# Indirect DMAs of GpSimd issued singly between its arithmetic, in a fused attention and expert kernel

## The chip, the cores and the metric

The kernel runs on one core of one Trainium2 chip. The metric is the device time of one execution in microseconds (us); lower is better. All inputs and outputs lie in the chip's memory (HBM) as f32.

## The reference

One transformer block over 32 batches of 256 tokens, 128 wide. Each batch has six modulation vectors. Attention has 16 heads of 8, with normalised queries and keys and a gate per head; the second half is a layer of 32 experts of which each token takes two.

```python
mod = (silu(c) @ wmod).reshape(32, 6, 1, 128)     # sa, ca, ga, sb, cb, gb
h = layernorm(x) * (1 + ca) + sa
q, gate = split(h @ Wq + bq); k = h @ Wk + bk; v = h @ Wv + bv
q, k = rmsnorm(q, qn_w), rmsnorm(k, kn_w)         # per head, 8 wide
attn = softmax(q @ k.T / sqrt(8))
x = x + ga * (((attn @ v) * sigmoid(gate)) @ Wo + bo)
h = layernorm(x) * (1 + cb) + sb
rw = softmax(h @ router_w.T)                      # 32 experts
vals, idx = top_k(rw, 2)
out = sum over the 2 experts e of a token: (h * w_e) @ W_e
x = x + gb * out
```

## The kernel before

**Batches as a pipeline.** The program is written out as steps, s = 0 to 39, and in step s nine batches are at work at once, each at another stage: b0 is batch s, b1 batch s-1, and so on to b8, batch s-8. Steps 0 to 34 are attention steps, 35 to 39 drain steps, and 13 turns with the last experts and combinations follow. Each engine has its own `attention_step`, in which the order of its operations is written by hand; semaphores join the engines. A wait at the head of an engine's program holds everything behind it on that engine.

**What a batch passes through.** Layer norm and the QKV product (TensorE, `misc`, L1910); `norm_qk` (GpSimd, L777, operation in L781), which waits for `rstd` of VectorE (`norms_newton_c`, L1313) and feeds TensorE's `transpose_qk`; a split of queries and keys into three bf16 parts, of which ScalarE makes the first two and GpSimd the third (`low_part`, L790, operation in L794); the parts go through DRAM (`q_d`, `k_d`) and come back per half of the heads as `q_aug` and `k_aug` (SP, L608 to L626). `scores_q` (TensorE, L1937) and `max_head` (VectorE, L1397) find each row's maximum, GpSimd splits it in two (`max_lead`, `max_lead_wide`, `max_rest`, L797 to L814), scores are taken again (L1972), ScalarE makes the exponentials (`exp_head`, L1089) and `probs_v` (TensorE, L1986) multiplies them with V, four times a batch; ScalarE copies each result out (`out_transposed`, L1095). Then output product and residual, the second layer norm (`scale_ln2`, L838, and `shift_ln2`, L842, operation in L847, on GpSimd), and the router: `less_largest` (GpSimd, L851, operations in L855 and L856) takes the largest logit off, ScalarE makes the exponentials `elg` (`router_exp`, L1141), and `chosen` (L864) and `chosen_ranks` (L873) help to find a row for each token and expert (`slot`).

**Scatter and gather.** The last two batches are computed with all experts. For batches 0 to 29 the tokens are scattered in DRAM by expert: `scatter(b, k)` (L899, DMA in L906) is one indirect DMA of GpSimd that writes 128 token rows of `h2` into `xs_d`; k = 0 to 3 are the two token blocks for the two experts. Batch n is scattered with k = 0, 1, 2 in step n+6 and with k = 3 in step n+7. Expert groups, four units of 128 rows each, run in steps 16 to 34 and in the end; `ys_sb` (ScalarE, L1151) copies their result out of PSUM, and it is stored in `ys_d`. `gather(n, ks)` (L909, DMA in L921) reads the rows of a batch back, one indirect DMA per k, and VectorE combines them. One batch is gathered per step in steps 25 to 34 (`gather_in`, L925); the other twenty are gathered in the drain steps and after them, four DMAs a batch in a row. That makes 120 scatters and 120 gathers.

**What sets the order around the change.** All indirect DMAs go through GpSimd's instruction stream and one software queue, in the order in which they stand. `shift_ln2` of a batch waits until the scatters of two batches earlier have landed (they read the same `h2` buffer); `less_largest` waits until `elg` of the batch before is done; `norm_qk` is the last operation of GpSimd's step and also waits for TensorE's transposes of the batch before. GpSimd's `scale_wo` (L826, operation in L831) waits for little and stands once in each step from 4 to 34, so it serves as a mark of the steps.

Of the kernel before, what the change touches and what calls it, by code (L numbers as in the profile page):

```python
# [60 lines left out]
FB = 4  # L61
# [25 lines left out]
def chunk_of(n):  # L87

    return next(k for k in CHUNKS if k.lo <= n < k.hi)
# [52 lines left out]
def groups_until(g, i):  # L142

    return (g - i + XB - 1) // XB


def combined_in(s):

    return COMBINED_IN.get(s, [])
# [71 lines left out]
def build(nc, x, Wq, bq, Wk, bk, Wv, bv, Wo, bo, qn_w, kn_w, router_w, expert_w, c_in, wmod, out):  # L221
# [10 lines left out]
    def sem(name):  # L232
        return ctx.enter_context(nc.semaphore(name))
# [4 lines left out]
    with ctx:  # L238
# [203 lines left out]
        scat = [sem(f"scat{i}") for i in range(2)]  # L442
# [7 lines left out]
        yg_ld = [sem(f"yg_ld{i}") for i in range(FB)]  # L450
# [11 lines left out]
        def wait(eng, s, n):  # L462

            if isinstance(n, int) and n <= 0:
                return
            eng.wait_ge(s, n)
# [52 lines left out]
        def past_first(task, b):  # L519

            if b is not None and not (isinstance(b.n, int) and b.n == 0):
                task(b)
# [204 lines left out]
        def _(gp):  # L727
# [61 lines left out]
            @of_batch  # L789
            def low_part(b):  # L790
                wait(gp, mid_d, b.n + 1)
                wait(gp, parts_st, 64 * b.n)
                gp.nop(nofuse=True)
                nc.gpsimd.tensor_tensor(parts[:, :, 2], rest[:], parts[:, :, 1], ALU.subtract).then_inc(lo_d, 1)  # L794

            @of_batch
            def max_lead(b):  # L797

                wait(gp, mx_d, H * (b.n + 1))
                gp.nop(nofuse=True)  # L800
                nc.gpsimd.tensor_copy(mlead[:], negmax[:]).then_inc(mlead_d, 1)
# [14 lines left out]
            @of_batch  # L816
            def x_plus_bias(b):

                wait(gp, xo_ld[b.par], 32 * (b.nth + 1))
                wait(gp, x1_done, b.n)  # L820
                gp.nop(nofuse=True)
                nc.gpsimd.tensor_tensor(xga[:], x_o[:, b.par], mod_o[:, b.par, 1:2, :].broadcast_to([P, TB, P]),
                                        ALU.add).then_inc(xga_d, 1)

            @of_batch
            def scale_wo(b):  # L826

                wait(gp, xo_ld[b.par], 32 * (b.nth + 1))
                wait(gp, wo_ps, b.n - 1)
                gp.nop(nofuse=True)  # L830
                nc.gpsimd.tensor_tensor(wo_b[:, b.par], wo[:], mod_o[:, b.par, 0, :], ALU.mult).then_inc(wob_d, 1)  # L831
# [9 lines left out]
            @of_batch  # L841
            def shift_ln2(b):  # L842
                wait(gp, h2a_d, b.n + 1)
                wait(gp, scat[b.par], 64 * min(b.nth, (NS + 1 - b.par) // 2))
                wait(gp, h2T_ps, b.n - 1)
                gp.nop(nofuse=True)
                nc.gpsimd.tensor_tensor(h2[:, b.par], h2a[:], mod_o[:, b.par, 2:3, :].broadcast_to([P, TB, P]),  # L847
                                        ALU.add).then_inc(h2_d, 1)

            @of_batch  # L850
            def less_largest(b):  # L851
                wait(gp, top_d, b.n + 1)
                wait(gp, elg_d, b.n)
                gp.nop(nofuse=True)
                nc.gpsimd.tensor_tensor(dlg[:, :, 0:E], lg[:], top[:, :, 0:1].broadcast_to([P, TB, E]), ALU.subtract).then_inc(dlg_d, 1)  # L855
                nc.gpsimd.tensor_tensor(dlg[:, :, E:E + TOPK], top[:, :, 0:TOPK], top[:, :, 0:1].broadcast_to([P, TB, TOPK]),  # L856
                                ALU.subtract).then_inc(dlg_d, 1)
# [9 lines left out]
            @of_sparse  # L867
            def chosen_ranks(b):
                wait(gp, rk_d, b.n + 1)
                wait(gp, oh_d, b.n + 1)  # L870
                wait(gp, slot_d, b.n)
                gp.nop(nofuse=True)
                nc.gpsimd.tensor_tensor(ohr[:].rearrange("p j t e -> p j (t e)"), oh[:].rearrange("p j t e -> p j (t e)"),  # L873
                                rk[:].rearrange("p t e -> p (t e)").unsqueeze(1).broadcast_to([P, TOPK, TB * E]),
                                ALU.mult).then_inc(ohr_d, 1)

            @of_sparse
            def keep_index(b):
                wait(gp, topi_d, b.n + 1)
                gp.nop(nofuse=True)  # L880
                nc.gpsimd.tensor_copy(idx_all[:, bass.ts(b.n, TOPK * TB)].rearrange("p (j t) -> p j t", t=TB),
                                      topi[:, :, 0:TOPK].rearrange("p t j -> p j t")).then_inc(idxa_d, 1)

            @of_batch
            def keep_weights(b):
                wait(gp, rsum_d, b.n + 1)
                gp.nop(nofuse=True)
                nc.gpsimd.tensor_tensor(p_all[:, bass.ts(b.n, TOPK * TB)].rearrange("p (j t) -> p j t", t=TB),
                                        elg[:, :, E:E + TOPK].rearrange("p t j -> p j t"),
                                        rsum[:].unsqueeze(1).broadcast_to([P, TOPK, TB]), ALU.mult).then_inc(p_d, 1)  # L890

            @of_sparse
            def keep_slot(b):
                wait(gp, slot_d, b.n + 1)
                gp.nop(nofuse=True)
                nc.gpsimd.tensor_copy(slot_all[:, bass.ts(b.n, TOPK * TB)], slot[:, b.par]).then_inc(slota_d, 1)

            @of_sparse
            def scatter(b, k):  # L899

                chunk = chunk_of(b.n)
                if chunk.c >= SETS and b.n == chunk.lo and k == 0:
                    gp.wait_ge(xsT_ps, CHUNKS[chunk.c - SETS].base + CHUNKS[chunk.c - SETS].groups)
                wait(gp, slot_d, b.n + 1)
                gp.nop(nofuse=True)
                nc.gpsimd.indirect_dma_start(xs_d[chunk.set], bass.IndirectOffsetOnAxis(ap=slot[:, b.par, k:k + 1], axis=0),  # L906
                                             h2[:, b.par, k % TB, :], None).then_inc(scat[b.par], 16)

            def gather(n, ks):  # L909

                chunk = chunk_of(n)
                if n == chunk.lo and ks[0] == 0:
                    gp.wait_ge(look, 4 * (chunk.c + 1))
                    for i in range(YB):
                        gp.wait_ge(yt_st[i], 16 * groups_until(chunk.base + chunk.groups, i))
                if ks[0] == 0:
                    wait(gp, mix_d, MIX * (n - FB) + 2 * TB)
                gp.nop(nofuse=True)
                for k in ks:
                    pair = n * TOPK * TB + k  # L920
                    nc.gpsimd.indirect_dma_start(  # L921
                        yg[:, n % FB, k, :], None, ys_d[chunk.c],
                        bass.IndirectOffsetOnAxis(ap=gidx[:, pair:pair + 1], axis=0)).then_inc(yg_ld[n % FB], 16)

            def gather_in(s, *ks):  # L925

                for n in combined_in(s):
                    gather(n, ks)

            def attention_step(s, ahead, b0, b1, b2, b3, b4, b5, b6, b7, b8):  # L930

                gather_in(s, 0, 1)
                scatter(b7, 3)
                x_plus_bias(b4)
                scale_wo(b4)
                copy_v(b2)
                keep_slot(b7)
                past_first(scale_wqkv, b0)
                low_part(b1)
                gather_in(s, 2)  # L940
                chosen(b6)
                scale_ln2(b5)
                keep_index(b6)
                chosen_ranks(b6)
                shift_ln2(b5)
                max_lead(b2)
                max_lead_wide(b2)
                max_rest(b2)
                gather_in(s, 3)
                scatter(b6, 0)  # L950
                scatter(b6, 1)
                keep_weights(b8)
                scatter(b6, 2)
                less_largest(b6)
                norm_qk(b0, 0)
                norm_qk(b0, 1)

            def drain_step(s, ahead, b0, b1, b2, b3, b4, b5, b6, b7, b8):

                if s == DRAIN:  # L960
                    scatter(b7, 3)
                for k in range(TOPK * TB):
                    scatter(b6, k)
                gather_in(s, 0, 1, 2, 3)
# [11 lines left out]
            for n in range(COMBINED, NS):  # L976
                gather(n, range(TOPK * TB))
# [1294 lines left out]
```

## Time and profile before

| | |
|---|---|
| median of three timed executions | 832.31 us (837.1, 832.31, 829.86) |
| span of the profiled execution, first to last instruction | 977.1 us |
| mean granted TensorE clock in it | 0.886 |
| busy: TensorE matmul, VectorE, ScalarE, GpSimd | 77%, 69%, 58%, 52% of the span |
| DMA traffic in the span | 141.70 MB, 145 GB/s |

The profiled execution is one of its own, beside the three timed ones. Its span is known, what lies around the span in the program's own time isn't. All rows of the trace are in microseconds of this span, single operations also in nanoseconds. TensorE is PE, with its weight loads PEld; VectorE is DVE, ScalarE ACT, GpSimd POOL, and SP is the engine whose queue carries most plain DMAs. In a row, `out<-in` are the program's names of what an operation writes and reads, L906 is the line, and "idle before" names what ended the idle time ahead of it: an operation, a DMA, "issue" where nothing is shown that it waited for, or "remote" where the releaser isn't found in the trace.

### The profile page before, as it was taken

What the parts mean: (1) busy time and instruction counts of PE and PEld (TensorE: products, weight loads), DVE (VectorE), ACT (ScalarE), POOL (GpSimd) and SP (SyncE); (2) the same over time, 40 slices, a digit from 0 to 9 for tenths busy, and PEclk for the clock granted to TensorE, in tenths of its full rate; (3) what the DMA queues carried; (4) which work ended last, traced back from release to release, by engine and by line L of the source; (5) the groups of instructions that cost most, each with busy time, mean ns of one, the idle gap of its engine ahead of it and who ended that gap; (6) DMA issues with size and microseconds to landing.
All of it is one profiled execution on the core that took longest, in us unless ns stands there. A gap on an engine that the chain in (4) does not pass through costs nothing.

```text
span 977.1 us, 23375 instructions
## 1 busy us (share of the span) xinstructions
PE 751.6 (77%) x6334; PEld 512.0 (52%) x6334; DVE 676.2 (69%) x2015; ACT 564.5 (58%) x1300; POOL 507.0 (52%) x846
## 2 busy tenths in 40 slices
PE   4668988988888889998889788887988762524765
PEld 1234655545554566665666555564655551514665
DVE  4757878878786878788888687788876252611556
ACT  3156877776775778877778676676666522512100
POOL 5112455566654555555556666676665535273253
PEclk8579999999997999999999999999898765766888
DMA  2555545466444567767566666665554433754632
GB/s 66 146 146 142 117 115 148 120 150 151 123 115 122 152 168 183 179 175 181 158 179 177 178 161 172 162 167 152 152 154 122 128 108 86 211 154 133 183 81 81
DMA packets 178001, 141.70 MB, mean 145 GB/s; under 512 B 19540, under 2 KB 162612, under 8 KB 177876
## 3 DMA queue, kind: packets, MB, share of 16 engines
q1 hardware_dynamic: 122804, 99.54, 39.8%
q10 hardware_dynamic: 47392, 24.92, 8.8%
q0 software_dynamic: 7680, 15.74, 5.8%
q8 instruction: 57, 0.93, 0.5%
q14 instruction: 68, 0.56, 0.2%
HBM read 81.77 MB, written 57.80 MB: 143 GB/s over the span
## 4 chain that ended last, share of the span: by engine, by line
PE 39%; DVE 15%; issue 14%; DMA 9%; another core or an unknown queue 9%; SPq 7%; ACT 5%; POOL 1%; ACTq 0%; DVEq 0%; POOLq 0%
PE mx_ps L1937 10%; PE st_ps L1972 7%; PE o_ps L1986 6%; DVE negmax L1397 5%; DMA k_aug<-k_d 4%; DMA k_d<-parts 4%; PE st_ps L2132 3%; SPq L650 2%; PE misc L1995 2%; PE misc L1910 2%; SPq L602 2%; ACT pr L1089 2%; PE st_ps L2117 1%; PE misc L2029 1%
## 5 line engine op out<-in xcount | busy, mean ns | idle before, releaser
L1397 DVE TENSOR_REDUCE negmax<-mx_ps 128x2 f32<-128x512 f32 x512 | 339.0, 686 | 123.4 <-PE mx_ps L1937 68.1
L1089 ACT ACTIVATE pr<-st_ps 128x512 f32<-128x512 f32 x512 | 285.2, 599 | 77.9 <-PE st_ps L1972 71.9
L1937 PE MATMUL mx_ps<-k_aug,q_aug 126*128 126x256 bf16 x1024 | 200.1, 287 | 68.0 <-DVE negmax L1397 26.0
L1972 PE MATMUL st_ps<-q_aug,k_aug 128*128 128x256 bf16 x1024 | 190.5, 285 | 0.8 <-ACT ys_sb L1151 0.3
L1986 PE MATMUL o_ps<-pr,v_aug 128*32 128x256 f32 x2048 | 145.7, 404 | 37.4 <-issue 31.4
L921 POOL DMA_INDIRECT yg<-ys_d,gidx x120 | 117.7, 981 | 95.6 <-DVE yb L1627 42.0
L1937 PEld LDWEIGHTS mx_ps<-k_aug,q_aug 126*128 126x128 bf16 x1024 | 84.3, 100 | 158.3 <-issue 148.2
L906 POOL DMA_INDIRECT xs_d<-h,slot x120 | 120.5, 1004 | 59.2 <-DVE slot L1500 33.9
L1972 PEld LDWEIGHTS st_ps<-q_aug,k_aug 128*128 128x128 bf16 x1024 | 101.4, 105 | 30.1 <-issue 11.1
L1986 PEld LDWEIGHTS o_ps<-pr,v_aug 128*32 128x32 f32 x2048 | 57.3, 112 | 89.2 <-issue 69.5
L1095 ACT ACTIVATE oT<-o_ps 128x256 f32<-128x256 f32 x128 | 49.2, 384 | 77.7 <-remote 43.3
L781 POOL TENSOR_TENSOR qn<-qkvg,rstd 128x256 f32<-128x256 f32 x64 | 39.1, 635 | 83.3 <-DVE rstd L1313 83.3
L2117 PE MATMUL st_ps<-ident,xs_sb 128*128 128x128 f32 x248 | 41.9, 299 | 34.8 <-DMA xs_sb<-xs_d 22.0
L794 POOL TENSOR_TENSOR parts<-rest,parts 128x512 bf16<-128x512 f32 x32 | 37.1, 1158 | 52.5 <-ACT parts L1077 52.5
L1910 PE MATMUL misc<-wq_b,hT 128*128 128x400 f32 x128 | 58.5, 545 | 1.0 <-ACT hT L1028 0.9
L1151 ACT ACTIVATE ys_sb<-mx_ps 128x512 f32<-128x512 f32 x25 | 14.9, 596 | 65.7 <-remote 42.6
L2117 PEld LDWEIGHTS st_ps<-ident,xs_sb 128*128 128x128 f32 x248 | 32.2, 156 | 37.8 <-issue 37.1
L1995 PE MATMUL misc<-ident,oT 128*128 128x128 f32 x256 | 43.3, 297 | 10.9 <-ACT oT L1095 7.4
L1146 ACT ACTIVATE xsT<-st_ps 128x512 f32<-128x512 f32 x62 | 36.5, 596 | 24.2 <-PE st_ps L2117 20.1
L2132 PE MATMUL mx_ps<-we,xsT 128*128 x200 | 37.2, 347 | 13.8 <-ACT xsT L1146 9.9
L2132 PE MATMUL st_ps<-we,xsT 128*128 x296 | 42.6, 288 | 2.8 <-issue 1.4
L1366 DVE TENSOR_TENSOR qkvg<-misc,bias_p 128x400 f32<-128x400 f32 x64 | 36.0, 564 | 12.0 <-PE misc L1910 6.7
(192 smaller groups left out, 1280.3 us busy)
## 6 DMA issues: line engine op xcount, KB each, us to landing
xs_sb<-xs_d SPq DMA_DIRECT2D x248, 64.0 KB
ys_d<-ys_sb ACTq DMA_DIRECT2D x62, 256.0 KB
q_aug<-q_d SPq DMA_DIRECT2D x64, 192.0 KB
mod_o<-mod_d SPq DMA_DIRECT2D x32, 256.0 KB
bias_p<-bias_d SPq DMA_DIRECT2D x32, 200.0 KB
q_d<-parts SPq DMA_DIRECT2D x32, 192.0 KB, 2.1
k_d<-parts SPq DMA_DIRECT2D x32, 192.0 KB, 2.5
k_aug<-k_d SPq DMA_DIRECT2D x64, 96.0 KB
```

The lines of the kernel that those rows point to most:

```text
L906: nc.gpsimd.indirect_dma_start(xs_d[chunk.set], bass.IndirectOffsetOnAxis(ap=slot[:, b.par, k:k + 1], axis=0), h2[:, b.par, k % TB, :], No ...
L921: nc.gpsimd.indirect_dma_start(yg[:, n % FB, k, :], None, ys_d[chunk.c], bass.IndirectOffsetOnAxis(ap=gidx[:, pair:pair + 1], axis=0)).the ...
L1089: nc.scalar.activation(pr[:, h % PR], st_ps[score_bank(b, h)][:], ACT.Exp, scale=SCALE).then_inc(exp_d, 1)
L1095: nc.scalar.activation(oT[:, g, :], o_ps[:, 0:NT], ACT.Copy).then_inc(oT_d, 1)
L1397: v.tensor_reduce(negmax[:, :, h], mx_ps[h % 2][:], AX.X, ALU.max, negate=True).then_inc(mx_d, 1)
L1910: t_.matmul(bank[:, 0:QKVG], hT[:, t * P:(t + 1) * P], wq_b[:, b.par], start=True, stop=True).then_inc(qkv_ps, 1)
L1937: last = t_.matmul(mx_ps[h % 2][:, qc], q_aug[b.par][0:MROW, h, qc * P:(qc + 1) * P], k_aug[b.par][0:MROW, h, :], start=True, stop=True)
L1972: last = t_.matmul(st_ps[score_bank(b, h)][:, kc], k_aug[b.par][:, h, kc * P:(kc + 1) * P], q_aug[b.par][:, h, :], start=True, stop=True)
L1986: last = t_.matmul(o_ps[32 * j:32 * j + VW, 0:NT], v_aug[b.par][:, kc, h, :], pr[:, h % PR, kc, :], start=(kc == 0), stop=(kc == TB - 1))
L1995: last = t_.transpose(bank[:, g * P:(g + 1) * P], oT[:, g, qc * P:(qc + 1) * P], ident[:])
L2117: last = t_.transpose(in_bank(g)[:, k * P:(k + 1) * P], xs_sb[:, g % XB, k, :], ident[:])
L2132: last = t_.matmul(out_bank(g)[:, k * P:(k + 1) * P], xsT[g % XB][:, k * P:(k + 1) * P], we[:, bass.ds(columns[k], P)], start=True, stop=True)
```

## The change

In GpSimd's attention step each scatter and gather gets a place of its own: gathers 0 to 3 before `low_part`, before `chosen_ranks`, before `max_lead` and after `max_rest`; scatters 0 and 1 of b6 after gather 3 and after `less_largest`. The third scatter (k = 2) of a batch moves to the start of the next step, and the fourth behind `low_part`. `less_largest` now stands before scatter 1. In the first drain step both remaining scatters of the batch before are issued. A helper `behind_last`, which would wait for the landing of the indirect DMA before, is added with a parameter `alone`, False in every call, so that it adds no wait. The instructions of the other engines and their order stay as they are.

```diff
--- before.py
+++ after.py
@@ -895,9 +895,18 @@
                 gp.nop(nofuse=True)
                 nc.gpsimd.tensor_copy(slot_all[:, bass.ts(b.n, TOPK * TB)], slot[:, b.par]).then_inc(slota_d, 1)
 
+            asked = []
+
+            def behind_last():
+
+                if asked:
+                    gp.wait_ge(*asked[-1])
+
             @of_sparse
-            def scatter(b, k):
-
+            def scatter(b, k, alone=False):
+
+                if alone:
+                    behind_last()
                 chunk = chunk_of(b.n)
                 if chunk.c >= SETS and b.n == chunk.lo and k == 0:
                     gp.wait_ge(xsT_ps, CHUNKS[chunk.c - SETS].base + CHUNKS[chunk.c - SETS].groups)
@@ -905,9 +914,12 @@
                 gp.nop(nofuse=True)
                 nc.gpsimd.indirect_dma_start(xs_d[chunk.set], bass.IndirectOffsetOnAxis(ap=slot[:, b.par, k:k + 1], axis=0),
                                              h2[:, b.par, k % TB, :], None).then_inc(scat[b.par], 16)
-
-            def gather(n, ks):
-
+                asked.append((scat[b.par], 64 * b.nth + 16 * (k + 1)))
+
+            def gather(n, ks, alone=False):
+
+                if alone:
+                    behind_last()
                 chunk = chunk_of(n)
                 if n == chunk.lo and ks[0] == 0:
                     gp.wait_ge(look, 4 * (chunk.c + 1))
@@ -921,43 +933,46 @@
                     nc.gpsimd.indirect_dma_start(
                         yg[:, n % FB, k, :], None, ys_d[chunk.c],
                         bass.IndirectOffsetOnAxis(ap=gidx[:, pair:pair + 1], axis=0)).then_inc(yg_ld[n % FB], 16)
-
-            def gather_in(s, *ks):
+                    asked.append((yg_ld[n % FB], 64 * (n // FB) + 16 * (k + 1)))
+
+            def gather_in(s, *ks, alone=False):
 
                 for n in combined_in(s):
-                    gather(n, ks)
+                    gather(n, ks, alone)
 
             def attention_step(s, ahead, b0, b1, b2, b3, b4, b5, b6, b7, b8):
 
-                gather_in(s, 0, 1)
-                scatter(b7, 3)
+                scatter(b7, 2)
                 x_plus_bias(b4)
                 scale_wo(b4)
                 copy_v(b2)
                 keep_slot(b7)
                 past_first(scale_wqkv, b0)
+                gather_in(s, 0)
                 low_part(b1)
-                gather_in(s, 2)
+                scatter(b7, 3)
                 chosen(b6)
                 scale_ln2(b5)
                 keep_index(b6)
+                gather_in(s, 1)
                 chosen_ranks(b6)
                 shift_ln2(b5)
+                gather_in(s, 2)
                 max_lead(b2)
                 max_lead_wide(b2)
                 max_rest(b2)
                 gather_in(s, 3)
                 scatter(b6, 0)
+                keep_weights(b8)
+                less_largest(b6)
                 scatter(b6, 1)
-                keep_weights(b8)
-                scatter(b6, 2)
-                less_largest(b6)
                 norm_qk(b0, 0)
                 norm_qk(b0, 1)
 
             def drain_step(s, ahead, b0, b1, b2, b3, b4, b5, b6, b7, b8):
 
                 if s == DRAIN:
+                    scatter(b7, 2)
                     scatter(b7, 3)
                 for k in range(TOPK * TB):
                     scatter(b6, k)
```

From the end of one gather step of GpSimd, before the change, with the last operations of `max_rest` first, to `norm_qk`:

```order
L814 TENSOR_TENSOR msplit<-negmax,mlead 128x2x16
L921 DMA yg<-ys_d,gidx 128x128
L906 DMA xs_d<-h,slot 69632x128 x2
L888 TENSOR_TENSOR p_all<-elg,rsum 128x4
L906 DMA xs_d<-h,slot 69632x128
L855 TENSOR_TENSOR dlg<-lg,top 128x2x32
L856 TENSOR_TENSOR dlg<-top 128x2x2
L781 TENSOR_TENSOR qn<-qkvg,rstd 128x2x16x8 x2
```

The same place of GpSimd after the change, where the scatter's DMA is L915 and the gather's L933:

```order
L814 TENSOR_TENSOR msplit<-negmax,mlead 128x2x16
L933 DMA yg<-ys_d,gidx 128x128
L915 DMA xs_d<-h,slot 69632x128
L888 TENSOR_TENSOR p_all<-elg,rsum 128x4
L855 TENSOR_TENSOR dlg<-lg,top 128x2x32
L856 TENSOR_TENSOR dlg<-top 128x2x2
L915 DMA xs_d<-h,slot 69632x128
L781 TENSOR_TENSOR qn<-qkvg,rstd 128x2x16x8 x2
L915 DMA xs_d<-h,slot 69632x128
```

Scatter 1 now stands between `less_largest` (L855, L856) and `norm_qk` (L781), and the third scatter is the first row of the next step, behind `norm_qk`.

From the start of a gather step of GpSimd to `max_lead`, before the change:

```order
L921 DMA yg<-ys_d,gidx 128x128 x2
L906 DMA xs_d<-h,slot 69632x128
L822 TENSOR_TENSOR xga<-x_o,mod_o 128x256
L831 TENSOR_TENSOR wo_b<-wo,mod_o 128x128
L752 COPY v_aug<-qkvg 128x32x8
L896 CAST slot_all<-slot 128x4
L763 TENSOR_TENSOR wq_b<-wqkv,caT 128x400
L794 TENSOR_TENSOR parts<-rest,parts 128x2x256
L921 DMA yg<-ys_d,gidx 128x128
L864 TENSOR_TENSOR mask<-oh 128x64
```

The start of such a step of GpSimd after the change, as far as `shift_ln2` (L847):

```order
L915 DMA xs_d<-h,slot 69632x128
L822 TENSOR_TENSOR xga<-x_o,mod_o 128x256
...
L763 TENSOR_TENSOR wq_b<-wqkv,caT 128x400
L933 DMA yg<-ys_d,gidx 128x128
L794 TENSOR_TENSOR parts<-rest,parts 128x2x256
L915 DMA xs_d<-h,slot 69632x128
L864 TENSOR_TENSOR mask<-oh 128x64
L838 TENSOR_TENSOR h2a<-xh,mod_o 128x256
L881 CAST idx_all<-topi 128x4
L933 DMA yg<-ys_d,gidx 128x128
L873 TENSOR_TENSOR ohr<-oh,rk 128x128
L847 TENSOR_TENSOR h<-h2a,mod_o 128x256
```

The run of three indirect DMAs at the start became three single ones: gather 0 before `low_part` (L794), the fourth scatter behind it, gather 1 before `chosen_ranks` (L873); gather 2 follows `shift_ln2`.

## Rows read from the trace of the kernel before

**Rows 1.** The head of the profile's page.

```profile
span 977.1 us, 23375 instructions
```

**Rows 2.** Four stretches (start:end): length, busy us of each engine (instructions), granted clock, DMA share, GB/s.

```profile
79.80:119.80 40.00, 35.90 (x328) 22.07 (x330) 33.11 (x87) 30.31 (x72) 12.10 (x24) 0.96 0.54 129
140.60:312.80 172.20, 148.84 (x1309) 90.51 (x1307) 139.04 (x425) 121.13 (x288) 98.85 (x184) 0.93 0.52 130
337.40:515.70 178.30, 160.34 (x1503) 112.14 (x1502) 146.03 (x433) 138.21 (x321) 99.29 (x186) 0.98 0.66 172
539.80:764.10 224.30, 182.76 (x1626) 123.07 (x1626) 166.80 (x499) 146.00 (x340) 143.06 (x238) 0.93 0.60 158
```

**Rows 3.** GpSimd groups: stretches one, two, four, four, then 79.8:764.1; busy us, mean ns, idle.

```profile
L831 POOL TENSOR_TENSOR wo_b<-wo,mod_o 128x128 f32<-128x128 f32 x3 | 1.4, 456 | 0.0
...
L906 POOL DMA_INDIRECT xs_d<-h,slot x32 | 31.9, 997 | 14.1 <-DVE slot L1500 7.7 <-issue 5.2
...
L906 POOL DMA_INDIRECT xs_d<-h,slot x36 | 36.6, 1018 | 10.3 <-issue 10.3
L921 POOL DMA_INDIRECT yg<-ys_d,gidx x36 | 35.9, 998 | 9.5 <-issue 6.6 <-DVE slot L1500 1.2
...
L831 POOL TENSOR_TENSOR wo_b<-wo,mod_o 128x128 f32<-128x128 f32 x31 | 14.2, 457 | 0.0
```

**Rows 4.** A step without indirect DMA in order of time: start, us, engine, operation.

```profile
112.15 1.07 PE L1986 MATMUL o_ps<-pr,v_aug 128*32 128x256 f32 x16
...
113.78 0.37 ACT L1095 ACTIVATE oT<-o_ps 128x256 f32<-128x256 f32 x1
```

**Rows 5.** A gather step, from gather 3 to `norm_qk`, in order of time.

```profile
601.06 1.01 POOL L921 DMA_INDIRECT yg<-ys_d,gidx  x1 [0.39 <-issue]
...
601.87 1.07 PE L1986 MATMUL o_ps<-pr,v_aug 128*32 128x256 f32 x16
...
602.37 1.01 POOL L906 DMA_INDIRECT xs_d<-h,slot  x1 [0.30 <-issue]
...
605.27 0.99 POOL L906 DMA_INDIRECT xs_d<-h,slot  x1 [0.16 <-issue]
...
606.21 0.38 ACT L1095 ACTIVATE oT<-o_ps 128x256 f32<-128x256 f32 x1 [2.66 <-remote]
...
607.14 0.26 ACT L1141 ACTIVATE elg<-dlg 128x68 f32<-128x68 f32 x1
...
607.54 0.28 POOL L855 TENSOR_TENSOR dlg<-lg,top 128x64 f32<-128x64 f32 x1 [1.28 <-issue]
...
607.79 0.19 POOL L856 TENSOR_TENSOR dlg<-top 128x4 f32<-128x4 f32 x1
...
609.18 1.22 POOL L781 TENSOR_TENSOR qn<-qkvg,rstd 128x256 f32<-128x256 f32 x2 [1.20 <-DVE rstd L1313]
```

**Rows 6.** Waits: engine and operation <- what ended it: us in all, times, longest.

```profile
ACT ys_sb L1151 <- remote: 50.2, 9, 19.8
POOL mlead L801 <- DVE negmax L1397: 42.9, 30, 5.0
...
PE mx_ps L1937 <- DMA k_aug<-k_d: 25.8, 15, 8.4
```

**Rows 7.** The step with the least time from `elg` to `norm_qk`, in order of time.

```profile
557.63 0.26 ACT L1141 ACTIVATE elg<-dlg 128x68 f32<-128x68 f32 x1
...
559.00 1.22 POOL L781 TENSOR_TENSOR qn<-qkvg,rstd 128x256 f32<-128x256 f32 x2 [0.47 <-DVE rstd L1313]
```

**Rows 8.** Gather 2 and `shift_ln2` in a gather step, and the page's landing of a part.

```profile
593.71 1.02 POOL L921 DMA_INDIRECT yg<-ys_d,gidx  x1 [0.15 <-issue]
...
597.82 0.73 POOL L847 TENSOR_TENSOR h<-h2a,mod_o 128x256 f32<-128x256 f32 x1
...
k_d<-parts SPq DMA_DIRECT2D x32, 192.0 KB, 2.5
```

**Rows 9.** The page's software queue: packets, MB, share of 16 engines' span.

```profile
q0 software_dynamic: 7680, 15.74, 5.8%
```

## The prediction

> **What bounds the kernel now.** I read the span and the median of the timed runs first, then a table of four stretches by engine, then GpSimd's groups in those stretches, then one step in order of time, and the list of waits last.
>
> The profiled span is 977.1 us [rows 1]; what lies around it is not shown, so the sum below is made against the span. The three timed runs have a median of 832.31 us, 144.8 us less. Before anything is priced, the reader has to ask what the profiled execution holds that the timed ones can't.
>
> The table of stretches [rows 2] runs from the start of one `scale_wo` of GpSimd to the start of another. The first stretch has three of them and no indirect DMA: two steps, 40.0 us, 20.0 each. The second has 32 scatters at four a step: eight steps in 172.2 us, 21.5 each. The third is eight steps with expert groups besides, 178.3 us, 22.3 each. The fourth has 36 scatters and 36 gathers: nine steps in 224.3 us, 24.9 each [rows 2, 3]. GpSimd is not full in any of them: 143.06 of 224.3 us is the highest share, and one indirect DMA occupies it for about 1.0 us.
>
> What gets longer is seen in one view of a step. In a quiet step the third `probs_v` starts on TensorE at 112.15 and ScalarE copies its result at 113.78, with no idle time of its own [rows 4]. In a gather step the same `probs_v` starts at 601.87, is booked at 1.07 us, and ScalarE gets its result only at 606.21, after 2.66 us of idling, with no releaser found ("remote" on a one-core program means just that). In between GpSimd issues the fourth gather and three scatters one behind another, 0.30 us apart inside the run [rows 5]. So TensorE's results come late while indirect DMAs are issued back to back. The same sign stands in the waits of the last part, where gathers run in long rows: ScalarE waits 50.2 us for `ys_sb` in nine places, 19.8 in the longest [rows 6]. I call this the pause.
>
> One other wait matters below: TensorE waits 25.8 us in 15 places for `k_aug` [rows 6]; that load is a thing the transfers beside it can delay.
>
> **The change part by part.** The number of instructions stays: 240 indirect DMAs, the same arithmetic, no wait added (the new helper is called with its default, which waits for nothing). Three things move, in 29 steps for the scatters and 10 for the gathers.
>
> *The pause.* The run of three at the end of a gather step and the start of the next (gather 0, gather 1, scatter 3) is broken up; of gather 3 and three scatters, the pair gather 3 and scatter 0 stays adjacent. In the span's own time I price it by stretches: a gather step falls at best to a step without gathers, 24.9 - 22.3 = 2.6 us, ten times, 26; and a scatter step loses half of what it has over a quiet one, (21.5 - 20.0) / 2 = 0.75 us, 19 times, 14.3. Together 40.3 us of the span. Whether the timed runs hold the pause at all is the question. Adding up what the span has of it: between 79.8 and 764.1 us stand 31 `scale_wo` [rows 3], so 30 steps, 684.3 us against 30 x 20.0 = 600, which is 84.3 over; with the 50.2 us of ScalarE's waits 134.5 us. The timed runs are 144.8 us shorter than the span. If they held the pause, there would be nothing else of that size in the trace to leave out. So I take 0 of the 40.3 us for the timed runs, and keep both ends, -40.3 and 0, for the range.
>
> A rule of the Trainium skill speaks to that. Its page "NOTIFIC — the notification-queue block", section "7.1 Overflow: three behaviours, one of which stalls the engine", says in my words that the block which writes out a profile's records loses none inside itself but holds the producer back, so that a full path can slow an engine. By that rule the pause would belong to the profiled execution alone and the change would be worth 0 there; by the stretches taken alone it would be worth -40.3. No view here shows that block.
>
> *Scatter 1 ahead of `norm_qk`.* `less_largest` now stands before scatter 1, and `norm_qk` right behind it. In the step shown the exponential `elg` ends at 607.40 (607.14 + 0.26), `less_largest` starts 0.14 later and ends, with its second half, at 607.98; then come 0.16 of issue, as before the third scatter now, and 1.02 for the scatter: `norm_qk` could start at 609.16, 1.76 us after `elg`'s end, and starts at 609.18 now [rows 3, 5]. That costs 0. In the step with the least room `elg` ends at 557.89 and `norm_qk` starts at 559.00, 1.11 us later instead of 1.76 [rows 7]: 0.65 lost. The mean of the two is 0.33, in ten gather steps 3.3 us; the steps without gathers I put at 0. Behind `norm_qk` is queued everything of the next step on GpSimd, and TensorE's `transpose_qk` waits for it. The bounds are 0 and 0.65 in all 29 steps, 18.9 us.
>
> *Gathers 1 and 2 and scatter 3 between the arithmetic.* Each takes 1.2 us with its issue. Scatter 3 takes the place that gather 2 has now. Gather 2 falls into the idle time before `max_lead` (42.9 us in 30 places, 1.43 each) [rows 6]; gather 1 goes two operations ahead of it, where GpSimd idles less than that on average or not at all, and what it makes late is caught up in the same 1.43 as far as that reaches. `shift_ln2` waits for scatter 3 of two batches earlier. That one now starts where gather 2 started, at 593.71; a transfer of the parts lands 2.5 us from its issue by the page, so at 596.2, and `shift_ln2` starts at 597.82 [rows 8]. Cost 0; if the landing took twice that, the wait would be 0.9 us (593.71 + 5.0 - 597.82). With both gathers' 2.4 and this 0.9 against 1.43, `max_lead` could come 1.9 us late in ten steps, 19 us; I take 0, since ten scatters more would have to land twice as late as the page's transfer, and keep the 19 for the upper end.
>
> *One scatter fewer beside the loads of the heads.* The third scatter of a batch leaves GpSimd at 605.27 [rows 5], in the last part of a step, where by the order of SP the second half of the heads is loaded; it now goes out after `norm_qk`. The software queue's packets take 5.8% of 16 engines' span [rows 9]: 56.7 us for 240 transfers, 0.24 us each. In 29 steps that is 6.8 us, if the load of `k_aug` is what TensorE waits for. The other end is 0, since TensorE waits for it in 15 places only [rows 6]. I take the whole, because a step without pauses is more often set by this load.
>
> The sum: 0 + 3.3 + 0 - 6.8 = -3.5 us, so 829 us for the timed runs, and 974 for the span without the pause's share (933 with it).
>
> **The rivals.**
>
> *The pause is there in the timed runs too.* For it: the delay in the gather step begins and ends with the indirect DMAs [rows 5], and a quiet step has none [rows 4]. Against: the 144.8 us. It would give 832.3 - 40.3 = 792 us; half a pause, 812.
>
> *Slower through `norm_qk`.* One mechanism: scatter 1 delays `norm_qk` by 1.76 us minus the time from the end of `elg` to the start of `norm_qk` now, and decides as soon as that time is under 1.76 us and TensorE waits at `transpose_qk`. For it: 1.11 us in the step of rows 7. Against: 1.78 in that of rows 5. At the mean, 0.33 us in all 29 steps, with no gain at the heads' load, it is 9.6 us: 842. At 0.65, 851; with the 19 us of a late `max_lead` as the only loss, 851 too.
>
> *The change does not separate what it should.* Gather 3 and scatter 0 remain neighbours. If that pair alone brings the pause, a gather step keeps most of it, and the span falls by the 14.3 us of the scatter steps only; the timed runs stay at 829 under my forecast and become 818 under the first rival. This shifts prices, not the signs.
>
> **How the numbers follow.** A measurement here tells about 1% from no change, 8.3 us. Forecast (no pause in the timed runs, small terms only): 0.60; its own range is 820 to 836, and 0.08 of it lies beyond 1% faster. The pause in the timed runs, whole or in part: 0.26, all faster. Slower through `norm_qk`: 0.14. So faster 0.34, same 0.52, slower 0.14. For eight times in ten the range leaves out half of the 0.26 below and about half of the 0.14 above: 800 to 841.
>
> **What would show it.** Right: in the profile after, ScalarE's idle time before the third `probs_v`'s copy shrinks in steps without gathers, the fourth stretch falls from 24.9 towards 22.3 us a step, the span falls by some 40 us, and the timed median hardly moves. `norm_qk` begins up to 0.7 us later behind `elg`. Wrong: the timed median falls with the span (then the pause is in every execution), or it rises, with TensorE waiting at `transpose_qk` for `norm_qk`, or with GpSimd idle before `shift_ln2` on a landing.

## The result and the profile after

| | before | after |
|---|---|---|
| median of the timed executions | 834.70 us | 845.57 us |
| ratio of the times, 95% interval | | 1.0127 (1.0077 to 1.0176) |
| span of the profiled execution | 977.1 us; a second one 829.6 us | 845.1 us |

The changed kernel is slower by 1.3%, some 11 us. I forecast 829 us with a range of 800 to 841. The median before is of four executions, the three known ahead and a fourth of 839.1 us. Each ratio here and below is against executions of the kernel before that ran beside it and leaves out those over 1.5% above the fastest of their kernel, so it need not be the quotient of the medians shown.

The span after, 845.1 us, can't be set against the 977.1 of [rows 1]. So the kernel before was run and profiled once more, unchanged (the first experiment), and in that profile the pause is absent: its span is 829.6 us. From here on "before" means this second profile wherever a row or a sum from a trace is meant. Its stretches and those after, cut at the same `scale_wo` operations as [rows 2]; before first, then after (start:end, length, busy us of PE, PEld, DVE, ACT, POOL, granted clock, DMA share, GB/s):

```profile
80.30:118.40 38.10, 34.54 (x318) 21.45 (x317) 32.50 (x83) 29.26 (x69) 12.09 (x23) 0.96 0.55 133
137.40:288.70 151.30, 137.62 (x1318) 86.57 (x1316) 139.47 (x427) 121.87 (x289) 98.60 (x184) 1.00 0.60 149
307.50:470.00 162.50, 156.35 (x1502) 109.80 (x1501) 145.55 (x432) 138.34 (x321) 98.84 (x186) 1.00 0.72 188
492.40:684.70 192.30, 175.56 (x1674) 121.83 (x1674) 165.25 (x505) 150.21 (x348) 142.75 (x237) 0.99 0.72 186
```

```profile
80.60:119.30 38.70, 35.35 (x322) 22.07 (x320) 32.54 (x84) 29.79 (x71) 12.07 (x24) 0.96 0.54 130
137.70:294.20 156.50, 141.01 (x1316) 87.91 (x1314) 139.62 (x424) 121.09 (x288) 99.64 (x184) 0.98 0.58 143
314.10:480.40 166.30, 157.58 (x1505) 109.90 (x1504) 147.45 (x432) 138.95 (x322) 100.36 (x186) 1.00 0.71 184
500.80:694.90 194.10, 174.27 (x1672) 119.93 (x1673) 168.98 (x507) 150.66 (x347) 145.88 (x237) 1.00 0.71 183
```

A step without indirect DMAs took 19.1 us, one with scatters 18.9, with experts 20.3, with gathers 21.4; in [rows 2] they were 20.0, 21.5, 22.3 and 24.9. So of the pause hardly anything is a property of the program. After, the stretch without indirect DMAs is the same within 0.6 us, and each of the three with scatters is longer: by 5.2, 3.8 and 1.8 us. The loss lies in the steps with scatters, and mostly in those without gathers, where I had put it at 0. The two spans differ by more than the times do, 15.5 us, and 5.3 of it lie behind the last `scale_wo` (144.9 us before, 150.2 after); that part is not scatter 1's, since the kernel with scatter 1 put back (below) has 149.9 us there and is as fast as before.

One scatter step, GpSimd's operations with `elg` (ScalarE) and `rstd` (VectorE) among them, before:

```profile
465.42 0.26 ACT L1141 ACTIVATE elg<-dlg 128x68 f32<-128x68 f32 x1
465.46 0.98 POOL L906 DMA_INDIRECT xs_d<-h,slot  x1 [0.16 <-issue]
466.37 0.23 DVE L1313 SCALAR_TENSOR_TENSOR rstd<-n1b,y 128x68 f32<-128x68 f32 x1
466.48 0.30 POOL L855 TENSOR_TENSOR dlg<-lg,top 128x64 f32<-128x64 f32 x1
466.73 0.20 POOL L856 TENSOR_TENSOR dlg<-top 128x4 f32<-128x4 f32 x1
466.88 1.22 POOL L781 TENSOR_TENSOR qn<-qkvg,rstd 128x256 f32<-128x256 f32 x2
```

The same batch's step after, with TensorE's transposes (L1939) of what `norm_qk` writes:

```profile
475.06 0.25 ACT L1156 ACTIVATE elg<-dlg 128x68 f32<-128x68 f32 x1
475.44 0.34 POOL L855 TENSOR_TENSOR dlg<-lg,top 128x64 f32<-128x64 f32 x1 [1.73 <-issue]
475.75 0.21 POOL L856 TENSOR_TENSOR dlg<-top 128x4 f32<-128x4 f32 x1
476.03 0.23 DVE L1328 SCALAR_TENSOR_TENSOR rstd<-n1b,y 128x68 f32<-128x68 f32 x1
476.21 1.00 POOL L915 DMA_INDIRECT xs_d<-h,slot  x1 [0.25 <-issue]
477.23 1.23 POOL L781 TENSOR_TENSOR qn<-qkvg,rstd 128x256 f32<-128x256 f32 x2
478.51 0.42 PEld L1939 LDWEIGHTS misc<-ident,qn 128*128 128x128 f32 x4 [0.62 <-POOL qn L781]
478.51 0.66 PE L1939 MATMUL misc<-ident,qn 128*128 128x128 f32 x4 [0.34 <-POOL qn L781]
```

Before, the last scatter runs while ScalarE and VectorE still make `elg` and `rstd`; `norm_qk` starts 0.28 us behind `rstd`'s end at 466.60. After, GpSimd first idles 1.73 us for `elg` and then issues a scatter while `rstd`, done at 476.26, waits: `norm_qk` starts 0.97 us behind it, and TensorE waits for `norm_qk`. Added up over the steps, from `rstd`'s end to `norm_qk`'s start and less the 0.18 us of a step without delay, this is 2.0 us before and 15.9 after; 16 steps start it 0.97 us or more behind `rstd`. One of the 16 is late by 3.0 us, step 29, since scatter 1 itself starts late there (last section). Lateness of `low_part` and `max_lead` is added up below in the same way: from the end of the ScalarE or VectorE operation that releases them to their start, less the 0.17 and 0.13 us of a step without delay, for `max_lead` in the gather steps alone.

The list of waits says the same (us in all, times, longest us). Before:

```profile
POOL qn L781 <- DVE rstd L1313: 51.2, 14, 12.3
...
PE mx_ps L1937 <- DMA k_aug<-k_d: 29.5, 27, 9.0
...
PE misc L1924 <- POOL qn L781: 3.8, 1, 3.8
...
PE misc L2038 <- POOL mask L864: 0.2, 1, 0.2
```

After:

```profile
POOL qn L781 <- DVE rstd L1328: 54.2, 14, 12.4
POOL dlg L855 <- issue: 44.3, 28, 2.5
...
PE mx_ps L1952 <- DMA k_aug<-k_d: 28.4, 19, 8.8
...
PE misc L1939 <- POOL qn L781: 10.4, 14, 3.4
```

The idle time moved from a place where it is free to one where it costs: `less_largest` (L855) now idles 44.3 us in 28 steps, where before it idled 0.9 us in all, and 14 times TensorE waits for `norm_qk`, where before it did once. The wait for `k_aug`, on which a term of the prediction hangs, is nearly the same.

### The profile page after: what moved, and what is told of

Read it like the earlier page. It is cut to its first block and busy times, and to the rows that moved or that the text cites. A ratio compares the mean times of both kernels' runs of the same rounds, so it can differ in the third digit from the quotient of the medians.

```text
span 845.1 us, 23375 instructions
## 1 busy us (share of the span) xinstructions
PE 712.3 (84%) x6334; PEld 488.1 (58%) x6334; DVE 679.7 (80%) x2015; ACT 566.1 (67%) x1300; POOL 512.8 (61%) x846
## 5 line engine op out<-in xcount | busy, mean ns | idle before, releaser
L1952 PE MATMUL mx_ps<-k_aug,q_aug 126*128 126x256 bf16 x1024 | 190.8, 279 | 53.1 <-DMA k_aug<-k_d 28.4
L1987 PE MATMUL st_ps<-q_aug,k_aug 128*128 128x256 bf16 x1024 | 181.3, 274 | 0.5 <-DMA q_aug<-mrows 0.4
L915 POOL DMA_INDIRECT xs_d<-h,slot x120 | 122.0, 1017 | 51.8 <-issue 25.7
L933 POOL DMA_INDIRECT yg<-ys_d,gidx x120 | 119.5, 996 | 43.3 <-issue 28.2
L2001 PE MATMUL o_ps<-pr,v_aug 128*32 128x256 f32 x2048 | 138.4, 388 | 3.0 <-ACT oT L1110 2.5
L1987 PEld LDWEIGHTS st_ps<-q_aug,k_aug 128*128 128x128 bf16 x1024 | 97.8, 100 | 24.6 <-issue 8.8
L2001 PEld LDWEIGHTS o_ps<-pr,v_aug 128*32 128x32 f32 x2048 | 54.8, 109 | 52.2 <-issue 31.1
L781 POOL TENSOR_TENSOR qn<-qkvg,rstd 128x256 f32<-128x256 f32 x64 | 39.2, 638 | 54.7 <-DVE rstd L1328 54.2
L1110 ACT ACTIVATE oT<-o_ps 128x256 f32<-128x256 f32 x128 | 48.8, 381 | 24.7 <-PE o_ps L2001 24.5
L794 POOL TENSOR_TENSOR parts<-rest,parts 128x512 bf16<-128x512 f32 x32 | 37.0, 1158 | 27.4 <-ACT parts L1092 27.3
L2147 PE MATMUL mx_ps<-we,xsT 128*128 x200 | 35.0, 334 | 15.0 <-ACT xsT L1161 14.4
L2147 PEld LDWEIGHTS st_ps<-we,xsT 128*128 128x128 f32 x296 | 35.9, 191 | 11.2 <-issue 11.1
L2147 PEld LDWEIGHTS mx_ps<-we,xsT 128*128 128x128 f32 x200 | 31.5, 242 | 18.2 <-issue 18.0
L2010 PE MATMUL misc<-ident,oT 128*128 128x128 f32 x256 | 39.1, 276 | 2.9 <-DVE table L1560 2.4
```

What stands on the lines that cost most here:

```text
L781: nc.gpsimd.tensor_tensor(qn[:, t].rearrange("p (k d h) -> p k h d", k=2, h=H), qkvg[:, b.par, t, 0:2 * P].rearrange("p (k h d) -> p k h d ...
L933: nc.gpsimd.indirect_dma_start(yg[:, n % FB, k, :], None, ys_d[chunk.c], bass.IndirectOffsetOnAxis(ap=gidx[:, pair:pair + 1], axis=0)).the ...
L1110: nc.scalar.activation(oT[:, g, :], o_ps[:, 0:NT], ACT.Copy).then_inc(oT_d, 1)
L1952: last = t_.matmul(mx_ps[h % 2][:, qc], q_aug[b.par][0:MROW, h, qc * P:(qc + 1) * P], k_aug[b.par][0:MROW, h, :], start=True, stop=True)
L1987: last = t_.matmul(st_ps[score_bank(b, h)][:, kc], k_aug[b.par][:, h, kc * P:(kc + 1) * P], q_aug[b.par][:, h, :], start=True, stop=True)
L2001: last = t_.matmul(o_ps[32 * j:32 * j + VW, 0:NT], v_aug[b.par][:, kc, h, :], pr[:, h % PR, kc, :], start=(kc == 0), stop=(kc == TB - 1))
```

## The experiments

Three theories of the loss stood. **A**: the scatter between `less_largest` and `norm_qk` makes `norm_qk` late. **B**: the gathers in the middle of the step make `max_lead` late. **C**: the third and fourth scatter, moved to the next step, delay what follows there.

**The kernel before again.** No edit.

> The kernel before, unchanged, run once more. Time: 1.00 of before, within 0.5% either way. Its profile decides on the pause: if the pause belongs to this program whenever it is profiled, the span is again some 975 us while the time is 830 to 840; if it belonged to that one capture, the span lies within 5 us of the time.

834.53 us, ratio 1.0010 (0.9982 to 1.0038); span 829.6 in an execution of 831.34 us. In it gather 3 and a scatter stand beside a `probs_v` as in [rows 5]:

```profile
588.06 1.01 POOL L921 DMA_INDIRECT yg<-ys_d,gidx  x1 [0.40 <-DVE slot L1500]
...
588.39 1.07 PE L1986 MATMUL o_ps<-pr,v_aug 128*32 128x256 f32 x16
589.38 1.06 POOL L906 DMA_INDIRECT xs_d<-h,slot  x1 [0.30 <-issue]
589.96 0.38 ACT L1095 ACTIVATE oT<-o_ps 128x256 f32<-128x256 f32 x1
```

ScalarE starts to copy the result 1.57 us after `probs_v`'s start, as in the quiet step of [rows 4] (1.63), not 4.34 as in [rows 5]. The pause belonged to that one capture; what made it is open.

**Scatter 1 back ahead of `less_largest`** in the changed kernel.

```diff
                 scatter(b6, 0)
                 keep_weights(b8)
+                scatter(b6, 1)
                 less_largest(b6)
-                scatter(b6, 1)
                 norm_qk(b0, 0)
```

> The changed kernel with scatter 1 ahead of less_largest instead of between it and norm_qk. Theory A (in the profile after, norm_qk starts 0.98 us behind rstd's end in 17 steps instead of 0.18, 0.8 x 17 = 13.6 us): the loss goes, 829 to 836 us, not over 1.003 of before. Theory B (the gathers in the middle make max_lead late) and theory C (the third and fourth scatter at the start of the next step and behind low_part): 844 to 848 us, as the changed kernel.

833.73 us, ratio 0.9977 (0.9952 to 1.0003). One line moved takes back the whole loss, 845.57 - 833.73 = 11.8 us between the medians of two occasions; by the two ratios, each against the kernel before on its own occasion, 1.5%, some 12.5 us. `norm_qk` is late in no step any more, and it idles before `rstd` in all 32:

```profile
POOL qn L781 <- DVE rstd L1328: 66.7, 32, 12.3
POOL dlg L855 <- issue: 14.9, 23, 0.9
```

The same kernel once more:

> e1 once more, beside e8 on the same chip. 831 to 836 us, 0.995 to 1.000 of before.

834.83 us, ratio 0.9973 (0.9933 to 1.0014).

**Scatters only**: the changed kernel's scatters with the gathers where they were before.

```diff
+                gather_in(s, 0, 1)
                 scatter(b7, 2)
...
-                gather_in(s, 0)
                 low_part(b1)
+                gather_in(s, 2)
                 scatter(b7, 3)
...
-                gather_in(s, 1)
                 chosen_ranks(b6)
                 shift_ln2(b5)
-                gather_in(s, 2)
```

> Scatters as in the changed kernel, gathers as before. Theory A and theory C: slower than before by 9 to 14 us, 843 to 848 us. Theory B: as before, 832 to 837 us.

855.27 us, ratio 1.0235 (1.0204 to 1.0266). Slower, as A and C had said, but 7 us beyond their upper end. The gathers in their old place are dearer beside the moved scatters: three indirect DMAs stand behind a late `norm_qk` and ahead of `low_part`, whose lateness adds up to 15.2 us (10.6 before, 5.5 after), and behind it gather 2 and scatter 3 stand ahead of `chosen`, for which TensorE now waits:

```profile
PE misc L2052 <- POOL mask L864: 11.5, 8, 1.7
```

**Gathers only**: the changed kernel's gathers, the scatters as before.

```diff
-                gather_in(s, 0, 1)
                 scatter(b7, 3)
...
+                gather_in(s, 0)
                 low_part(b1)
-                gather_in(s, 2)
...
+                gather_in(s, 1)
                 chosen_ranks(b6)
                 shift_ln2(b5)
+                gather_in(s, 2)
                 max_lead(b2)
```

> Gathers as in the changed kernel, scatters as before. Theory A and theory C: as before, 832 to 837 us. Theory B: 842 to 848 us.

835.55 us, ratio 1.0006 (0.9975 to 1.0038). Theory B falls: `max_lead` is late by 2.4 us in sum there, and it costs nothing that can be measured.

**Third and fourth scatter only**: as "scatters only", with scatter 1 ahead of `less_largest`.

> Third and fourth scatter moved as in the changed kernel, gathers as before, scatter 1 ahead of less_largest. The prediction's term for the loads of the heads (6.8 us gained): 826 to 830 us. If that term is nothing: 832 to 837 us, as before. If the moved scatters themselves delay low_part: over 840 us.

841.14 us, ratio 1.0056 (1.0027 to 1.0086). Neither the 6.8 us gained nor theory C as I had put it: the moved scatters cost some 5 us as long as the gathers stand where they were, and `low_part` is no later than before (10.5 us in sum against 10.6). What is late is `chosen`, behind gather 2 and scatter 3 in a row; TensorE waits for it 7.5 us in 8 places, before 0.2 in one. That this wait is the 5 us is read from the list and was not tested alone:

```profile
PE misc L2052 <- POOL mask L864: 7.5, 8, 1.4
```

With the gathers spread as well (scatter 1 put back, above) there is no such wait and no loss.

**Twice the cost**: scatter 0 too behind `less_largest`, in the changed kernel.

```diff
-                scatter(b6, 0)
                 keep_weights(b8)
                 less_largest(b6)
+                scatter(b6, 0)
                 scatter(b6, 1)
                 norm_qk(b0, 0)
```

> The changed kernel with scatter 0 too behind less_largest, so two scatters stand between it and norm_qk. Theory A (GpSimd's time ahead of norm_qk is on the path): 1.2 us more in each of the 17 steps that are late now, 20 us, and up to as much again in the other 12: 865 to 880 us. If the step has slack beyond the first 0.8 us or the 11 us have another cause: 843 to 848 us.

868.78 us, ratio 1.0380 (1.0338 to 1.0423), 23.2 us above the changed kernel (some 21 by the ratios). `norm_qk`'s lateness in sum is 42.3 us, and TensorE's wait for it three times as long:

```profile
PE misc L1939 <- POOL qn L781: 31.8, 21, 3.8
```

**Arithmetic in the scatter's place**, with scatter 1 ahead of `less_largest`. The added work writes to a scratch tile only.

```diff
                 less_largest(b6)
+                hold(b6)
                 norm_qk(b0, 0)
...
+                nc.gpsimd.tensor_tensor(held[:, 0:QKVG], wqkv[:], wqkv[:], ALU.mult).then_inc(held_d, 1)
+                nc.gpsimd.tensor_tensor(held[:, QKVG:QKVG + 64], wqkv[:, 0:64], wqkv[:, 0:64], ALU.mult).then_inc(held_d, 1)
```

> e1 (scatter 1 ahead of less_largest) with 1.15 us of arithmetic on a scratch tile between less_largest and norm_qk, where the changed kernel has the scatter. If GpSimd's time is what costs: 841 to 848 us, as the changed kernel. If it is the transfer, landing beside other loads, that costs: 830 to 836 us, as e1.

848.75 us, ratio 1.0144 (1.0108 to 1.0180): as dear as the scatter, so no transfer is needed for a loss of this size. It isn't quite the test that it was meant to be. In 16 of the 26 steps `norm_qk` starts within 0.05 us of the arithmetic's end, so it could not have started earlier; but in 15 of these `rstd` is late too, since VectorE's operation takes longer beside GpSimd's, and `norm_qk` stands 0.17 us behind its end. What VectorE's delay adds to the time by itself isn't separated:

```profile
458.48 0.85 POOL L951 TENSOR_TENSOR held<-wqkv 128x400 f32<-128x400 f32 x1
458.60 0.81 DVE L1340 SCALAR_TENSOR_TENSOR rstd<-n1b,y 128x68 f32<-128x68 f32 x1
459.29 0.29 POOL L952 TENSOR_TENSOR held<-wqkv 128x64 f32<-128x64 f32 x1
459.58 1.22 POOL L783 TENSOR_TENSOR qn<-qkvg,rstd 128x256 f32<-128x256 f32 x2
```

**One scatter behind `less_largest`, nothing else**, in the kernel before.

```diff
-                scatter(b6, 2)
                 less_largest(b6)
+                scatter(b6, 2)
                 norm_qk(b0, 0)
```

> The kernel before with one edit: its third scatter behind less_largest instead of ahead of it. Theory A: norm_qk 0.8 us late in some 17 steps as in the changed kernel, 844 to 850 us. If the loss comes from the third and fourth scatter's move to the next step: 832 to 837 us.

842.44 us, ratio 1.0088 (1.0056 to 1.0120). The one edit alone makes the kernel before slower by 7 us, a little under what I had expected. `norm_qk` is late by 15.0 us in sum, 13 more than before, so here about half of the lateness reaches the end; from the kernel with scatter 1 put back to the changed one it was 11.8 of 15.9 us, and in the doubling 23.2 of 26.4. Why the share differs stays open.

**`low_part` first**: scatter 1 put back, and `x_plus_bias`, `scale_wo` and gather 0 behind `low_part`.

```diff
                 scatter(b7, 2)
-                x_plus_bias(b4)
-                scale_wo(b4)
                 copy_v(b2)
...
-                gather_in(s, 0)
                 low_part(b1)
+                gather_in(s, 0)
+                x_plus_bias(b4)
+                scale_wo(b4)
                 scatter(b7, 3)
```

> e1 with x_plus_bias, scale_wo and gather 0 moved behind low_part. In e1's profile low_part starts 3.7 us late in sum, behind x_plus_bias that waits for mod_o and behind gather 0. If that lies on the path: 828 to 832 us, 0.99 to 0.995 of before. If low_part has slack there: 832 to 836 us, as e1.

838.84 us, ratio 1.0029 (1.0002 to 1.0056): a miss. `low_part` is on time in each step, but the work stands ahead of `max_lead` now, which in the gather steps is late: 7.7 us in sum, against 2.0 with scatter 1 put back alone. That this makes the loss was not tested alone.

**Indirect DMAs where GpSimd idles**: scatter 1 put back, `x_plus_bias` and `scale_wo` behind `scale_wqkv` but ahead of `low_part`, and gather 2 behind `max_rest`.

```diff
                 scatter(b7, 2)
-                x_plus_bias(b4)
-                scale_wo(b4)
                 copy_v(b2)
                 keep_slot(b7)
                 past_first(scale_wqkv, b0)
+                x_plus_bias(b4)
+                scale_wo(b4)
                 gather_in(s, 0)
...
-                gather_in(s, 2)
                 max_lead(b2)
                 max_lead_wide(b2)
                 max_rest(b2)
+                gather_in(s, 2)
                 gather_in(s, 3)
```

> e1 with x_plus_bias and scale_wo behind scale_wqkv (so that their wait for mod_o comes last, still ahead of low_part) and gather 2 behind max_rest, in the stretch ahead of less_largest. From e1's profile: low_part 3.7 us late in sum falls to about 1, max_lead 1.7 us late falls to 0, norm_qk stays on time because GpSimd idles 0.9 us before less_largest and 0.5 us before norm_qk against 1.2 us that come in. Theory A: 828 to 832 us, below e1 and before. If max_lead and low_part have slack of their own: 833 to 837 us.

830.03 us, ratio 0.9933 (0.9906 to 0.9961): faster than the kernel before by 0.7%, and by 4.8 us than scatter 1 put back alone, run beside it, though the two intervals overlap (0.9933 to 1.0014 there). The edit moves three operations at once, and which of them gains isn't separated. `low_part` is late by 1.1 us in sum (3.7 with scatter 1 put back alone), `max_lead` by 0.3 (2.0), `norm_qk` by 0.8 (0), and GpSimd waits more for VectorE's `negmax` and ScalarE's `parts` (30.3 and 24.5 us with scatter 1 put back alone), as in its list of waits:

```profile
POOL qn L781 <- DVE rstd L1328: 63.2, 27, 12.4
POOL mlead L801 <- DVE negmax L1412: 40.4, 28, 5.1
POOL parts L794 <- ACT parts L1092: 33.4, 26, 3.4
```

## Why the prediction was wrong

**The pause, taken as 0: right.** The profiled execution held something that the timed ones did not; the second profile of the same kernel shows it without. The adding up behind it (134.5 us) counts 7.6 us of `ys_sb`'s waits twice, those before 764.1 us; 127 us would have said the same. The rival that had the pause in the timed runs (792 us) falls. The rule from the Trainium skill ("NOTIFIC — the notification-queue block", section "7.1 Overflow: three behaviours, one of which stalls the engine") is neither borne out nor refuted: a profiled execution can run as fast as a timed one (829.6 us of span in 831.34), so recording alone does not bring the pause, and what did on that occasion no run shows.

**Scatter 1 ahead of `norm_qk`, taken as 3.3 us: the step that failed.** It measured 11.8 us, by moving that one line back. The mechanism was named, in the second rival and in the last sign of being wrong (the time rises, with TensorE waiting for `norm_qk`); its size was wrong in both of its factors. The first is the loss of a step. I took the distance from `elg` to `norm_qk` from two gather steps of a profile that I had just found to be stretched by the pause (1.78 and 1.11 us), put 1.76 us as what the change needs, and came to 0.33, the mean of two. In the step shown the distance from `elg`'s end to `norm_qk`'s start is 466.88 - 465.68 = 1.20 before and 477.23 - 475.31 = 1.92 after, 0.72 lost; what really releases `norm_qk` is `rstd`, which ends 0.92 us behind `elg` there. The second factor is the number of steps. I put the steps without gathers at 0 without a row of one, and ten of the 16 late steps have no gathers. 16 steps of 0.72 are 11.5 us, an estimate from these rows that meets the 11.8.

The rival's price, 842 us, is near the 845.57, and I gave it 0.14; that it came so near is luck, since it had 0.33 us in all 29 steps for 0.72 in 16. Nor are there 29: 32 batches give `norm_qk` to steps 0 to 31 only, so 26 steps with scatters have one, seven of them gather steps and not ten.

**One scatter fewer beside the loads of the heads, taken as -6.8 us: wrong.** TensorE's wait for `k_aug`, which this term was to shorten, is 29.5 us before and 28.4 after, and 28.0 and 25.0 in the two profiles with scatter 1 put back: a change no larger than the difference between two profiles of one kernel. The third and fourth scatter alone made 841.14 us. With the gathers spread, what is left of the whole change without scatter 1's place is 0.9977 and 0.9973 of before, some 2 us, with 1 just inside both intervals.

**Gathers 1 and 2 between the arithmetic, taken as 0: right for the change** (1.0006), with the limit that "gathers only" shows: the place of a gather has a price only together with what else stands there. The upper end of 19 us for a late `max_lead` was not reached; after, its lateness is 3.9 us in sum.

**No separation of gather 3 and scatter 0:** without the pause this rival has nothing to act on.

The sum with the measured terms: 0 + 11.8 - 2 = about 10 us; measured 10.9. That the two agree is no check of its own, since both terms are measured through the same kernel with scatter 1 put back. The range ended 4.6 us too low, at 841, since it left out half of the rival that came true.

## What to carry to other kernels

Where an engine runs its program in the order written, an operation is free where the engine would wait anyway, and costs whatever of its time does not fit between the releases of its two neighbours (here 1.0 us of scatter and 0.5 of `less_largest` between `elg` and an `rstd` that came 0.9 us later; half to nine tenths of the lateness reached the end): look for the idle time ahead of the operation, and ask whether its releaser comes before or after the next one's. When a profiled span is much longer than the timed median, distances inside it are no prices; take another profile first, or keep bounds as wide as the operation itself (here 1.2 us a step).

## What was not expected of the hardware

**A VectorE operation with two inputs was held up by GpSimd arithmetic.** Per line, over the run with arithmetic in the scatter's place and the one without it (mean ns in the next to last field):

```profile
L1340 DVE SCALAR_TENSOR_TENSOR rstd<-n1b,y 128x68 f32<-128x68 f32 (+2 forms) x37 | 17.6, 475 | 5.1 <-DVE n1b L1329 0.5
```

```profile
L1328 DVE SCALAR_TENSOR_TENSOR rstd<-n1b,y 128x68 f32<-128x68 f32 (+2 forms) x37 | 8.1, 220 | 5.1 <-DVE n1b L1317 0.5
```

The mean rose from 220 to 475 ns, and in the step shown above it was 0.81 us, ending when GpSimd's 0.85 us operation did. The Trainium skill says so ("SBUF — State Buffer", section "Who interferes with whom": a VectorE instruction with two SBUF inputs contends with a GpSimd instruction that reads SBUF), and these rows agree. Beside a scatter it hardly rose: after the change `rstd` took its 0.23 us in the step below, in which it lies wholly inside one, and the longest in any profile without that arithmetic is 0.39 us.

```profile
210.38 1.00 POOL L915 DMA_INDIRECT xs_d<-h,slot  x1 [0.31 <-issue]
...
210.58 0.23 DVE L1328 SCALAR_TENSOR_TENSOR rstd<-n1b,y 128x68 f32<-128x68 f32 x1
```

**One indirect DMA waits by itself.** The 114th of the 240 on GpSimd, in each kernel scatter 1 of step 29, starts after 0.57 to 2.44 us of idling in twelve of the thirteen profiles and after 0.16 us in that of the last experiment. The program has it wait for nothing that scatter 0 of that step has not waited for already. After the change:

```profile
606.97 1.03 POOL L915 DMA_INDIRECT xs_d<-h,slot  x1 [2.44 <-issue]
```

This makes the one step that is late by 3.0 us. What it waits for stays open: the traces name nothing but, in one run, an `elg` for which the program does not have it wait.
